# One-hot rows built per pair, four early pairs of x rows in place of six, and TensorE waiting for the gather

## What was changed

The early pairs are four and sit at other turns, so that 16 more of the transfers go to the table stage. The one-hot rows are built for one pair at a time, by two instructions instead of three for two pairs, in six sets. The wait for the gathered rows moves from VectorE, ahead of its multiplication, to TensorE, ahead of the transposes; the window sums of an older pair are issued ahead of that wait and of the transposes. GpSimd waits for `fil_done` of turn s-3 instead of s-2. The third and fourth early pair wait for steps of the first node chunk. The statistics of the early rows, which VectorE computed ahead of the first turn, are spread over turns 1 to 7, and ScalarE no longer waits for them before its first turn. The split of fb2 moves into the branch that handles left-over edges.

```diff
-EARLY_PAIRS = 6
+EARLY_PAIRS = 4
-BATCH = 2
-OH_SETS = 3
+OH_SETS = 6
-EARLY_TURNS = (20, 40, 64, 84, 108, 128)
+EARLY_TURNS = (30, 50, 72, 92)
+REACH = XG - LAG
+STAT_TURNS = tuple(range(1, EARLY_PAIRS + 1))
+VAR_TURN, STD_TURN, SCALE_TURN, EARLY_FROM = 5, 6, 7, 8
...
+            table_at = {2: (s_tr, 0), 3: (s_res, 0)}
             for t in range(EARLY_PAIRS * L):
+                if t % L == 0 and t // L in table_at:
+                    signal, c = table_at[t // L]
+                    pool.wait_ge(signal, run(c))
...
                 if i >= XG:
-                    pool.wait_ge(fil_done, run(s - 2))
+                    pool.wait_ge(fil_done, run(s - REACH))
...
-            act.wait_ge(s_var, 3)
-            act.activation(e_moments[:, 2, :], e_moments[:, 2, :], ACT.Sqrt).then_inc(s_std, 1)
...
-            act.wait_ge(s_rstd, 3)
             turns(pair, task)
...
-            for t in range(EARLY_PAIRS * L):
-                if t % L == 0:
-                    dve.wait_ge(e_gathered[t // L], 16 * L)
-                i = dve.bn_stats(stats[:, t, :], e_x[:, t, :])
-            i.then_inc(s_step, 1)
-            step[0] += 1
-            dve.wait_ge(s_step, step[0])
-            moments_of(stats[:, 0:EARLY_PAIRS * L, :], e_moments)
-            scales_of(e_moments, 3)
...
+            def one_hots(s):
+                nodes, to = iota[:, 0:WIN], onehot[:, s % OH_SETS, :, :]
+                dve.tensor_scalar(to[:, 0, :], nodes, ends[:, 0, s:s + 1], None, ALU.is_equal).then_inc(oh_done, 1)
+                dve.wait_ge(oh_done, 2 * s + 1)
+                dve.scalar_tensor_tensor(out=to[:, 1, :], in0=nodes, scalar=ends[:, 1, s:s + 1], in1=to[:, 0, :],
+                                         op0=ALU.is_equal, op1=ALU.subtract).then_inc(oh_done, 1)
...
                     rows_of = xg[:, i % XG, :, :]
-                    dve.wait_ge(gathered[i % XG], (i // XG + 1) * 16 * L)
...
                 row_sums(s % SETS, 1, msg).then_inc(red_done, 1)
+                if s in STAT_TURNS:
+                    early_stats(STAT_TURNS.index(s))
+                elif s == VAR_TURN:
+                    dve.wait_ge(s_step, step[0])
+                    moments_of(stats[:, 0:EARLY_PAIRS * L, :], e_moments)
+                elif s == SCALE_TURN:
+                    scales_of(e_moments, 3)
...
                 pe.wait_ge(red_done, run(s, LAG))
+                for a in SUMS_AT.get(s, ()):
+                    pair_sums(a)
+                if s in MAIN_OF and s not in HALVED:
+
+                    pe.wait_ge(gathered[MAIN_OF[s] % XG], (MAIN_OF[s] // XG + 1) * 16 * L)
                 by_edge(s)
                 if s + 1 < PAIRS:
                     filters(s + 1)
-                for a in SUMS_AT.get(s, ()):
-                    pair_sums(a)
```

More of the change, by code:

```diff
@@ L94 @@
 assert [o[2] for o in OUTS].count(len(GROUPS) - 1) == 1
+STAT_TURNS = tuple(range(1, EARLY_PAIRS + 1))
+VAR_TURN, STD_TURN, SCALE_TURN, EARLY_FROM = 5, 6, 7, 8
+assert VAR_TURN > STAT_TURNS[-1]
 EARLY_STEPS = dict(relu=0, transposed=1, copied=2, first=3, middle=4, second=5, rows=6)
@@ L107, in tasks @@
 def tasks():
-    done, free, outs, halves = [], 0, list(range(len(OUTS) - 1)), list(range(2 * EARLY_PAIRS))
+    done, free, outs, halves = [], EARLY_FROM, list(range(len(OUTS) - 1)), list(range(2 * EARLY_PAIRS))
     for s in range(PAIRS):
@@ L229, in gnn_layer @@
         sums = sb("sums", [P, SETS + 2, 2, F])
-        onehot = sb("onehot", [P, OH_SETS, BATCH, 2, WIN])
+        onehot = sb("onehot", [P, OH_SETS, 2, WIN])
         e_x = sb("e_x", [P, EARLY_PAIRS * L, F])
@@ L447, in pair @@
                         add_fb2(a)
+                if s == STD_TURN:
+                    act.wait_ge(s_var, 3)
+                    act.activation(e_moments[:, 2, :], e_moments[:, 2, :], ACT.Sqrt).then_inc(s_std, 1)
             def task(kind, step, b, n):
@@ L452, in task @@
                         act.wait_ge(n_tr, n - 1)
+                    if n == 0:
+                        act.wait_ge(s_rstd, 3)
                     for j in range(TPG):
@@ L597, in _ @@
             dve.tensor_tensor(high, first_ps, d_last.rearrange(flat), ALU.max).then_inc(s_cover, 1)
[L599 to L612, removed]
             dve.tensor_tensor(ends[:, 0, :], first_ps, bases[:, :], ALU.subtract).then_inc(s_rel, 1)
@@ L638, in _, with early_stats @@
                               ALU.add).then_inc(s_left, 1)
-            for t in range(EARLY_PAIRS * L):
-                if t % L == 0:
-                    dve.wait_ge(e_gathered[t // L], 16 * L)
-                i = dve.bn_stats(stats[:, t, :], e_x[:, t, :])
-            i.then_inc(s_step, 1)
-            step[0] += 1
-            dve.wait_ge(s_step, step[0])
-            moments_of(stats[:, 0:EARLY_PAIRS * L, :], e_moments)
-            scales_of(e_moments, 3)
+            def early_stats(r):
+                dve.wait_ge(e_gathered[r], 16 * L)
+                for t in range(r * L, (r + 1) * L):
+                    i = dve.bn_stats(stats[:, t, :], e_x[:, t, :])
+                if r == EARLY_PAIRS - 1:
+                    i.then_inc(s_step, 1)
+                    step[0] += 1
             dve.wait_ge(s_hx, run(N_CHUNKS - 1))
@@ L689, in pair @@
             def pair(s):
-                if s % BATCH == 0:
-                    one_hots(s // BATCH)
+                one_hots(s)
                 if s in HALVED:
@@ L765, in _ @@
                     dve.wait_ge(s_out[i], 16 * len(OUTS[i::2]))
+                dve.tensor_copy(fb2_part[:, 0, :], rows[:, 0, :]).then_inc(s_fb2, 1)
+                dve.wait_ge(s_fb2, 1)
+                dve.tensor_tensor(fb2_rest[:, 0, :], rows[:, 0, :], fb2_part[:, 0, :], ALU.subtract).then_inc(s_fb2, 1)
+                dve.wait_ge(s_fb2, 2)
+                dve.tensor_copy(fb2_part[:, 1, :], fb2_rest[:, 0, :]).then_inc(s_fb2, 1)
+                dve.wait_ge(s_fb2, 3)
+                dve.tensor_tensor(fb2_rest[:, 1, :], fb2_rest[:, 0, :], fb2_part[:, 1, :], ALU.subtract).then_inc(s_fb2, 1)
+                dve.wait_ge(s_fb2, 4)
+                dve.tensor_copy(fb2_part[:, 2, :], fb2_rest[:, 1, :]).then_inc(s_fb2, 1)
+                dve.wait_ge(s_fb2, 5)
+                dve.wait_ge(s_set, 1)
+                for i in range(3):
+                    dve.tensor_copy(fb2_rows[32 * i:32 * i + 1, :, :],
+                                    fb2_part[32 * i:32 * i + 1, i:i + 1, :].to_broadcast([1, TPG, F])).then_inc(s_fb2, 1)
                 dve.sem_inc(r_msg, 1)
@@ L848, in _ @@
             pe.wait_ge(s_res, run(N_CHUNKS - 1))
-            pe.wait_ge(s_fb2, 8)
             pe.wait_ge(s_wts, 16)
@@ L886, in add_up @@
                 for m in range(2):
-                    i = pe.matmul(sum_ps[:, to:to + WIN], sums[:, at, m, :], onehot[:, s // BATCH % OH_SETS, s % BATCH, m, :],
+                    i = pe.matmul(sum_ps[:, to:to + WIN], sums[:, at, m, :], onehot[:, s % OH_SETS, m, :],
                                   start=False, stop=stop and m == 1)
@@ L952, in _ @@
             with pe.If(n > 0):
+                pe.wait_ge(s_fb2, 8)
                 with pe.Fori(0, EDGE_TILES) as t:
```

## What the kernel has to compute

```python
h = relu(layernorm(x))                     # x: 6250 nodes x 128
W = silu(edge_attr_50 @ fw1 + fb1) @ fw2 + fb2   # 206250 edges x 128
y = silu(h @ aw1 + ab1) @ aw2 + ab2        # node rows, 6250 x 128
msg = W * y[src]
agg = segment_sum(msg, dst)                # dst is sorted
out = x + h + silu(agg @ ow1 + ob1) @ ow2 + ob2
```

## The kernel as it stood

| | us |
|---|---|
| time, median of three (lowest, highest) | 2370.78 (2362.3, 2391.74) |
| profiled execution, time | 2379.23 |
| its span | 2377.4 |
| TensorE busy | 1294.4 (54%) |
| VectorE busy | 1178.4 (50%) |
| ScalarE busy | 521.0 (22%) |
| GpSimd busy | 1525.0 (64%) |

### One profiled run, no edit

How to read it: one execution, slowest core, us unless ns; L and a number is a source line. 1 busy time by engine, 2 the same in 40 slices (tenths; PEclk the granted TensorE clock), 3 DMA queues, 4 the chain that set the end, 5 groups by cost and what they waited for, 6 DMA issues and landing times.

```text
span 2377.4 us, 13107 instructions
## 1 busy us (share of the span) xinstructions
PE 1294.4 (54%) x4526; PEld 697.0 (29%) x4526; DVE 1178.4 (50%) x1404; ACT 521.0 (22%) x545; POOL 1525.0 (64%) x1619
## 2 busy tenths in 40 slices
PE   2436554555555565575565565545555545554556
PEld 1313222233232332232333332322332222322323
DVE  3645554554544455554555454445544445444445
ACT  2422222222221222221221221212222122212111
POOL 7246666665666666666666666567666676666664
PEclk8767777777777787786777776677777677777767
DMA  4312212212222222212212212212212222212211
GB/s 141 143 32 82 76 51 83 81 47 80 65 67 83 54 78 81 82 50 82 86 47 82 83 47 87 74 47 90 82 49 82 82 53 81 84 49 82 59 45 38
DMA packets 62292, 171.46 MB, mean 72 GB/s; under 512 B 27088, under 2 KB 29648, under 8 KB 59024
## 3 DMA queue, kind: packets, MB, share of 16 engines
q0 software_dynamic: 51584, 105.75, 17.2%
q1 hardware_dynamic: 8192, 61.32, 6.9%
q10 hardware_dynamic: 2448, 3.54, 0.4%
HBM read 164.08 MB, written 6.42 MB: 72 GB/s over the span
## 4 chain that ended last, share of the span: by engine, by line
another core or an unknown queue 40%; PE 29%; ACT 14%; issue 13%; DVE 2%; DMA 0%; SPq 0%; ACTq 0%; DVEq 0%
PE banks L872 16%; ACT hid L441 7%; ACT hid L435 7%; PE banks L864 7%; PE banks L879 3%; PE banks L887 1%; PE banks L811 1%; ACT hs L455 1%; DVE stats L544 0%; PE banks L818 0%; ACT mid L464 0%; DMA xs<-in_x 0%; DMA node_table<-res 0%; PE banks L806 0%
## 5 line engine op out<-in xcount | busy, mean ns | idle before, releaser
L369 POOL DMA_INDIRECT xg<-node_table,src x1564 | 1478.4, 945 | 813.8 <-issue 452.7
L872 PE MATMUL banks<-hid,wts 128*128 128x512 f32 x806 | 539.4, 805 | 572.1 <-ACT hid L435 407.5
L672 DVE TENSOR_TENSOR banks<-banks,xg 128x1024 f32<-128x1024 f32 (+1 forms) x198 | 241.1, 1218 | 1078.8 <-remote 897.9
L864 PE MATMUL banks<-attr,wts 50*128 50x512 f32 x806 | 291.7, 804 | 426.2 <-issue 222.9
L675 DVE TENSOR_REDUCE sums<-banks 128x128 f32<-128x1024 f32 (+1 forms) x408 | 494.1, 1211 | 13.7
L441 ACT ACTIVATE hid<-banks,cols 128x1024 f32<-128x1024 f32 x202 | 224.7, 1112 | 895.2 <-remote 408.0
L435 ACT ACTIVATE hid<-banks,cols 128x1024 f32<-128x1024 f32 x202 | 224.6, 1112 | 835.4 <-remote 637.2
L872 PEld LDWEIGHTS banks<-hid,wts 128*128 128x128 f32 x806 | 180.5, 248 | 764.5 <-ACT hid L435 435.4
L879 PEld LDWEIGHTS banks<-ident,hid 128*128 128x128 f32 x1612 | 222.1, 169 | 201.6 <-issue 191.0
L879 PE MATMUL banks<-ident,hid 128*128 128x128 f32 x1612 | 280.2, 329 | 0.0
L679 DVE TENSOR_TENSOR banks<-banks,other 128x1024 f32<-128x1024 f32 (+1 forms) x204 | 248.7, 1219 | 7.0
(11 more groups left out here) (89 smaller groups left out, 280.8 us busy)
## 6 DMA issues: line engine op xcount, KB each, us to landing
attr<-in_attr SPq DMA_DIRECT2D x25, 2048.0 KB
xg<-node_table,src POOLq DMA_INDIRECT x1564
out<-res ACTq DMA_DIRECT2D x8, 256.0 KB
xs<-in_x SPq DMA_DIRECT2D x3, 512.0 KB, 6.5
node_table<-res SPq DMA_DIRECT2D x3, 512.0 KB, 3.0
out<-res ACTq DMA_DIRECT2D x5, 192.0 KB
spare<-in_dst SPq DMA_DIRECT2D x1, 808.0 KB
src<-in_src SPq DMA_DIRECT2D x1, 808.0 KB
```

The source lines that it names most:

```text
L369: pool.indirect_dma_start(xg[:, i % XG, j, :], None, table[:, :], bass.IndirectOffsetOnAxis(ap=src[:, s * L + j:s * L + j + 1], axis=0))\
L672: dve.tensor_tensor(to, to, rows_of, ALU.mult).then_inc(signal, 1)
L864: i = pe.matmul(hid_ps[:, GC * half:GC * half + GC], fw1_s[at, :], attr[at, cols_of], start=True, stop=True)
L872: i = pe.matmul(hid_ps[:, at], w["fw2_s"][:, :], hid[:, s % 2, at], start=True, stop=True)
```

## Timing with the edit

Run time went down by 1.1%.

| | before | after |
|---|---|---|
| time, median (lowest, highest) of 10 | 2380.55 (2362.3, 2396.5) | 2355.94 (2348.22, 2360.82) |
| span of the profiled execution | 2377.4 | 2352.8 |
| first transfer from the table starts | 102.91 | 74.17 |
| sixth table pair starts | 175.50 | 134.97 |
| last table transfer starts | 2354.75 | 2325.01 |

The ratio is 0.9892, with a 95% interval of 0.9861 to 0.9924: the kernel is faster by 1.1%, 25 us.

What follows compares the result with a forecast made beforehand. The prediction took GpSimd's gathers to bound the turns. From 2371 us, +23 for added transfers, -20 for the first wait and -4 for an earlier table gave about zero; -30 for the reach led to 2342 us, range 2250 to 2400.

Steps and rivals of the forecast that it cites:

- Two more pairs through the table: Table stage on GpSimd: 16 more transfers at 1.43 us each, predicted to add 23 us.
- The first wait of GpSimd: GpSimd's 22.9 us wait before the sixth pair: turns starting some 30 us earlier shrink it, about -20 us.
- The table a few us sooner: Before the turns: fewer early transfers beside the loads of x and shorter VectorE work start table transfers sooner, -4 us.
- The reach: GpSimd's slots in the turns: using five instead of four cuts a tenth of about 300 us of other waits, -30 us.
- The feared loss: TensorE in the turns, held behind landings, lengthens each GpSimd pause by half a microsecond: +42 us, 2413 us without the reach's gain.

## Looking back

### Why the prediction was right, though most of its terms were not

The forecast was 2342 us (2250 to 2400), 29 us of gain on the 2370.8 us known then. Measured were 2355.9 us, 25 us less than the 2380.6 us of the kernel before. That the gains are so near to each other is luck: the sum was made of four terms, one gain of 30 us did not come, and one put at 4 us was 29.

- **Two more pairs through the table, +23 us: near.** A table transfer costs 1.42 us with its share of pauses, after the change as before (1.423 and 1.431 us), and 16 of them 23 us. With four early pairs in place of six as the only change, the stretch from the sixth pair to the last transfer grew by 17.9 us; with the whole change it grew from 2179.3 to 2190.0 us, by 10.8. The difference lies in single pauses: those above 6 us, without the first wait, sum to 39.8 us before and 21.8 us after. What shortened them is not shown.
- **The first wait of GpSimd, 22.9 us, shrinks to a few, -20 us: half of it.** It went to 11.1 us. The argument was that turns start 30 us sooner without the early statistics. They do: ScalarE's first filter follows the table's first transfer by 13 us, where it was 47. But that hardly helps. With the statistics put back in front of the first turn, and the rest of the change kept, the sixth pair moved by 2 us and the kernel took 2354.7 us. The turns that start sooner stop inside GpSimd's run of 40 transfers, where signals between the other engines come late. The longer reach (GpSimd starts on a slot one turn earlier) made part of the difference: with GpSimd waiting for turn s-2 again the wait was 17.4 us. The rest stays open.
- **The table a few us sooner, -4 us: the step that was mis-sized.** It came 28.7 us sooner, 102.9 to 74.2 us, and this is the main cause of the measured outcome. In the kernel before, VectorE and ScalarE stood still in the node stage for 16.6 and 17.2 us, from about 54 us to 71.2 us, and went on together 7.6 us behind the last of 48 early transfers. With four early pairs in place of six as the only change, the table started at 81.6 us, and the kernel took 2369.0 us, 0.9953 of before: behind the price of the 16 transfers about 10 us of gain are left. With the whole change but no waits between the early pairs it started at 81.9 us (2365.4 us), with the waits at 74.2. So 21 of the 28.7 us come from the number of early transfers, nearly 8 from the pause in them; the shorter VectorE work, which the prediction named beside them, gave the table nothing (81.6 us without it, 81.9 with it). The prediction had seen late signals in the turns and did not look for them in the node stage, where the same kind of transfers run.
- **The reach, -30 us: nothing of that size.** The prediction took a tenth off the 300 us of GpSimd's other waits. With the reach put back alone the kernel took 2362.9 us, and those waits (289.5 us) were those of the changed kernel (288.6). The 7 us by which the sixth pair starts sooner with the longer reach come back as 7 us between the last transfer and the end, which is why the end of the kernel takes 27.8 us instead of 22.7. What is left is 4.4 us between the spans and 7 us between the medians, with intervals that overlap.
- **The feared loss, TensorE held behind a landing, +42 us: absent.** With the landing waited for by VectorE again the kernel took 2359.8 us, and GpSimd's waits were 304.1 us against 303.6.

The terms by position in the trace: table -28.7, table to sixth pair -11.8, sixth pair to last transfer +10.8, last transfer to the end +5.1, together -24.6 us, the difference of the two spans.

Why about 290 us of pauses stay in the turns is shown only in part. They are no missing slots (the longer reach leaves their sum as it is) and no fixed rate of the transfers: with GpSimd made to wait for each pair's landing, pauses were 2.7 us behind 8 transfers, the long waits of VectorE without a known releaser went away, and the kernel took 2561.9 us, since there were 195 pauses instead of 78. What holds a signal back while GpSimd issues indirect transfers no trace here shows; whether it is the issuing or the transfers still under way, no run here separates.

### What to carry to other kernels

A run of indirect transfers on GpSimd was not free here for the engines that don't use its data: look in every stage that it overlaps for several engines that wake in the same instant, a few us behind the run. Work moved "ahead, into idle time" of GpSimd can delay the stage that it overlaps by more than it saves later, as the fifth and sixth early pair did; place a pause in it, or do less of it. And a longer lead of the bound engine over the others bought nothing in the steady state here, and was paid back at the end.

### What the runs showed of the hardware

- An indirect transfer of 128 rows of 512 bytes took GpSimd 0.94 us in the median and 0.30 us of issue, before and after the change; none from the table took longer than 1.12 us. The Trainium skill, "SBUF — State Buffer", in its box on the "DVE blocks DMA" trap, warns that VectorE can lock GpSimd out while descriptors are written. No row here shows such a stretch: the disturbance went the other way, from GpSimd's transfers to the signals of the others.
- In a run of transfers the delay grows. In the changed kernel VectorE's multiplication started 0.0 us late in the median where it could have started 5 to 10 us into a run, 4.1 us at 10 to 15 us and 10.3 us at 20 to 25 us; one example are transposes that ended at 1607.2 us and the multiplication at 1622.0, 14.8 us later, and the longest delay was 24.2 us, in the run of 40. Chains of short dependent VectorE instructions can suffer too: the early statistics of six pairs took 33 us where they began 12 us into a run and reached 45 us into it, those of four pairs 9 us where they lay between 11 and 20 us of it.
- After a run of 8 transfers GpSimd went on 2.7 us later in the mean and 6.1 us at most, once the last had landed. The Trainium skill, "DMA: Bandwidth & Descriptors", in its anatomy of a transfer from GpSimd, gives 2.0 us and the bytes at 436 GB/s, which is an estimate of 2.2 us for 64 KB: the mean pause is half a microsecond above it.
